# A DLRM tower with two cross layers: ids on all partitions, one-hots by tile, look-ups and picks between moment steps

## The edit

The host lays the ids of the small fields out by tile, and a DMA reads them onto all 128 partitions (`on_all`): tile 0 first on ACT's queue (512 KB in SBUF), the other three tiles last on that queue (1536 KB). `broadcast` is gone. DVE makes the one-hots from the loaded ids, one tile at a time into two buffers. The look-ups of tile 0 stand between the set-up products, its picks and `half_a` ahead of `low_terms`. The look-up of the next tile stands behind each moment step, its pick behind each `bands`. A step multiplies eight wide operands (128 columns of `prod`) and then eight narrow ones (77 columns), with a semaphore for each kind, and ACT evicts the wide banks first. Tile t+1's second `spread` stands before and after `relu2`, the first step of a tile no longer waits for `s_y`, and `keep_clock` is gone; 16 filler products stand in the set-up instead. The PSUM banks are dealt out anew.

```diff
--- before.py
+++ after.py
...
-WARM = 6
-FILL = 12
+WARM = 16
+FILL = 16
...
+FOLDS = DONE["fold"]
+HIGH = DONE["ctB"] + 4
+
+HOME = [RING[q % len(RING)] for q in range(DONE["ctB"])] + [0, 1, 2, 0] + [3, 4, 5, 7] + [0, 1, 2, 0]
+FREE = [max([p + 1 for p in range(q) if HOME[p] == HOME[q]], default=0) for q in range(len(SETUP))]
+
+BEHIND = {6: 0, 8: 1, FOLDS - 1: 2, FOLDS: 3, FOLDS + 1: 4, FOLDS + 2: 5}
...
-        placef = sb("placef", [len(SMALL), BATCH])
+        idb = sb("idb", [P, TILES, len(SMALL) * P], I32)
         place_of = sb("place_of", [P, 1], I32)
         placef_of = sb("placef_of", [P, 1])
-        onehot = sb("onehot", [P, len(SMALL), BATCH])
+        onehot = sb("onehot", [P, 2, len(SMALL) * P])
+        chunk_no = sb("chunk_no", [P, MAXC], I32)
...
-        picked = sb("picked", [P, 512])
+        picked = w1p[:, 0, 0:512]
         rows = [sb(f"rows{t}", [P, FIELDS, EMB]) for t in range(TILES)]
...
-        Z1, Z2 = bank[0], bank[7]
-        L1 = [bank[3], bank[4], bank[5], bank[7]]
-        L2, L3 = bank[0:2], bank[2]
-
-        ARRIVE = [[6, 7, 6, 7, 6, 7], [1, 2, 3, 4, 5, 1]]
...
-            def broadcast():
-
-                pe.wait_ge(s_place, 1)
-                for e in range(len(SMALL)):
-                    nc.tensor.matmul(bank[e][:], with_dims(ident[0:len(SMALL), e:e + 1], (0, P)), placef[:],
-                                     start=True, stop=True).then_inc(s_bc, 1)
-
-            def look_up(t, picks):
-
-                for pick in picks:
-                    e0, e1 = PICKS[pick]
-                    ps = bank[ARRIVE[t > 0][pick]]
-                    if t == 0 and pick >= 2:
+            def look_up(t, pick):
+
+                e0, e1 = PICKS[pick]
+                ps = arrive(t, pick)
+                if pick == 0:
+                    pe.wait_ge(s_oh, t + 1)
+                if t == 0:
+                    if pick == 0:
+                        pe.wait_ge(s_small, 16)
+                    if pick >= 2:
                         pe.wait_ge(s_pick, pick - 1)
-                    elif t and pick == 5:
-                        pe.wait_ge(s_pick, t * len(PICKS) + 1)
-                    for e in range(e0, e1):
-                        c = slice(SPLACE[e] - SPLACE[e0], SPLACE[e + 1] - SPLACE[e0])
-                        mm = nc.tensor.matmul(ps[:, c], onehot[:, e, t * P:(t + 1) * P],
-                                              small[:, SPLACE[e]:SPLACE[e + 1]], start=True, stop=True)
-                    mm.then_inc(s_em, 1)
+                else:
+                    pe.wait_ge(s_pick, t * len(PICKS) + pick)
+                for e in range(e0, e1):
+                    c = slice(SPLACE[e] - SPLACE[e0], SPLACE[e + 1] - SPLACE[e0])
+                    mm = nc.tensor.matmul(ps[:, c], onehot[:, t % 2, e * P:(e + 1) * P],
+                                          small[:, SPLACE[e]:SPLACE[e + 1]], start=True, stop=True)
+                mm.then_inc(s_em, 1)
 
...
-            def moments(t):
-                pe.wait_ge(s_pa, t + 1)
-                pe.wait_ge(s_diag, (t + 1) * LATE_PART)
-                pe.wait_ge(s_late, t + 1)
-                pe.wait_ge(s_pick, (t + 1) * len(PICKS))
-                for s in range(STEPS):
-                    b0 = 3 * (s % 2)
-                    if s == 1 and t:
-                        pe.wait_ge(s_h1, t * MT1)
-                    if s >= 2:
-                        pe.wait_ge(s_e0, t * STEPS + s - 1)
-                        pe.wait_ge(s_eg, t * STEPS + s - 1)
-                    for g in range(GSTEP):
-                        G = s * GSTEP + g
-                        if G % GPROD == 0:
-                            pe.wait_ge(s_pb, t * PRODS + G // GPROD + 1)
-                        m0 = bank[b0 + g // GBANK][:].rearrange("p (g r j) -> p g r j", g=GBANK, r=QUADS)
-                        m1 = bank[b0 + 2][0:M1, :].rearrange("p (g r j) -> p g r j", g=GSTEP, r=QUADS)
-                        nc.tensor.matmul(m0[:, g % GBANK, :, 0:JW], prod[:, G, 0:P], diag[:, G, :, :], start=True, stop=True)
-                        mm = nc.tensor.matmul(m1[:, g], prod[:, G, P:P + M1], diag[:, G, :, JLOW:], start=True, stop=True)
-                    mm.then_inc(s_mom, 1)
-
-            def z2_low():
-                for j in range(HALF):
+            def step(t, s):
+
+                b0 = 3 * (s % 2)
+                if s == 0:
+                    pe.wait_ge(s_pa, t + 1)
+                    pe.wait_ge(s_diag, (t + 1) * LATE_PART)
+                    pe.wait_ge(s_late, t + 1)
+                if s == 1:
+                    if t:
+                        pe.wait_ge(s_y, t)
+                    else:
+                        pe.wait_ge(s_sf, DONE["v1"])
+                if s >= 2:
+                    pe.wait_ge(s_e0, t * STEPS + s - 1)
+                for g in range(GSTEP):
+                    G = s * GSTEP + g
+                    if G % GPROD == 0:
+                        pe.wait_ge(s_pb, t * PRODS + G // GPROD + 1)
+                    m0 = bank[b0 + g // GBANK][:].rearrange("p (g r j) -> p g r j", g=GBANK, r=QUADS)
+                    mm = nc.tensor.matmul(m0[:, g % GBANK, :, 0:JW], prod[:, G, 0:P], diag[:, G, :, :], start=True, stop=True)
+                mm.then_inc(s_m0, 1)
+                if s >= 2:
+                    pe.wait_ge(s_e1, t * STEPS + s - 1)
+                    pe.wait_ge(s_eg, t * STEPS + s - 1)
+                for g in range(GSTEP):
+                    G = s * GSTEP + g
+                    m1 = bank[b0 + 2][0:M1, :].rearrange("p (g r j) -> p g r j", g=GSTEP, r=QUADS)
+                    mm = nc.tensor.matmul(m1[:, g], prod[:, G, P:P + M1], diag[:, G, :, JLOW:], start=True, stop=True)
+                mm.then_inc(s_m1, 1)
+
+            def z2_low(j0, j1):
+                for j in range(j0, j1):
                     nc.tensor.matmul(Z2[:, 0:P], v0[:, j, :], t0[:, j, :], start=j == 0, stop=False)
...
-            def keep_clock(t):
-
-                pe.wait_ge(s_turn[1], t + 1)
-                for _ in range(FILL):
-                    nc.tensor.matmul(bank[2][:, 0:P], ident[:], ident[:], start=True, stop=True)
-
-            broadcast()
             for q in range(DONE["ctB"]):
                 make(q)
-            pe.wait_ge(s_oh, len(SMALL))
-            pe.wait_ge(s_small, 16)
-            look_up(0, (0, 1))
+                if q in BEHIND:
+                    look_up(0, BEHIND[q])
+            pe.wait_ge(s_sf, FREE[DONE["ctB"]])
+            for _ in range(FILL):
+                nc.tensor.matmul(bank[0][:, 0:P], ident[:], ident[:], start=True, stop=True)
             for q in range(DONE["ctB"], DONE["v1"]):
                 make(q)
-            look_up(0, (2, 3, 4, 5))
-            pe.wait_ge(s_sf, DONE["v1"])
+            pe.wait_ge(s_sf, HIGH)
             pe.wait_ge(s_pad, 1)
             for t in range(TILES):
-                if t:
-                    pe.wait_ge(s_y, t)
-                if t == TILES - 1:
-                    keep_clock(t)
-                moments(t)
-                if t < TILES - 1:
-                    pe.wait_ge(s_e0, t * STEPS + 3)
-                    pe.wait_ge(s_eg, t * STEPS + 3)
-                    look_up(t + 1, (0, 1))
-                pe.wait_ge(s_e0, t * STEPS + STEPS)
-                pe.wait_ge(s_eg, t * STEPS + STEPS)
+                more = t < TILES - 1
+                for s in range(STEPS):
+                    step(t, s)
+                    if more:
+                        if s == 0 and t == 0:
+                            pe.wait_ge(s_sf, DONE["v1"])
+                        look_up(t + 1, s)
                 if t == 0:
+                    pe.wait_ge(s_e0, STEPS - 1)
+                    pe.wait_ge(s_e1, STEPS - 1)
+                    pe.wait_ge(s_eg, STEPS - 1)
                     for q in range(DONE["v1"], len(SETUP)):
                         make(q)
                     pe.wait_ge(s_sf, len(SETUP))
                     pe.wait_ge(s_vec, 32)
                     pe.wait_ge(s_wt, 48)
-                if t < TILES - 1:
-                    look_up(t + 1, (2, 3, 4))
-                z2_low()
-                if t < TILES - 1:
-                    look_up(t + 1, (5,))
-                z2_high()
+                pe.wait_ge(s_e0, (t + 1) * STEPS)
+                z2_low(0, 6)
+                if more:
+                    look_up(t + 1, 4)
+                z2_low(6, HALF)
+                if more:
+                    look_up(t + 1, 5)
+                z2_high(t)
                 if t == 0:
                     pe.wait_ge(s_z1w, 1)
+                pe.wait_ge(s_eg, (t + 1) * STEPS)
                 z1()
-                if t < TILES - 1:
-                    pe.wait_ge(s_pick, (t + 2) * len(PICKS))
...
+                          on_all(io["idt"], 1, TILES - 1)).then_inc(s_idb[1], 16)
 
...
                 for s in range(STEPS):
                     b0 = 3 * (s % 2)
-                    act.wait_ge(s_mom, t * STEPS + s + 1)
```

(173 more changed lines are left out.)

37 lines of the change are left out of this document (19 added, 18 removed).

## The computation

```python
def _cin_layer(x_prev, x0, W, b):
    return jnp.einsum('bik,bjk,hij->bhk', x_prev, x0, W) + b[None, :, None]
...
x1 = _cin_layer(inputs, inputs, W1, b1)      # W1: 128 x 26 x 26
x2 = _cin_layer(x1, inputs, W2, b2)          # W2: 128 x 128 x 26
res = jnp.concatenate([x1, x2], axis=1)
return jnp.sum(res, axis=-1)
...
e = jnp.stack([tbl_0[ids[:, 0]], tbl_1[ids[:, 1]], ..., tbl_25[ids[:, 25]]], axis=1)
z = _L0_rec_ref(e, L0_rec_W1, L0_rec_b1, L0_rec_W2, L0_rec_b2)
z = z.reshape(z.shape[0], -1)
h = jnp.concatenate([z, dense_ctx], axis=1)
h = jnp.maximum(h @ W_top1 + b_top1, 0.0)    # 272 -> 512
h = jnp.maximum(h @ W_top2 + b_top2, 0.0)    # 512 -> 256
y = h @ W_top3                               # 256 -> 1
```

## Where the time went without the edit

| | before |
| --- | --- |
| median of 3 runs | 200.53 us (198.76 to 203.16) |
| the profiled execution's own time | 202.43 us |
| its span in the trace | 200.6 us |
| PE busy | 175.5 us, 87% |
| DVE busy | 119.9 us, 60% |
| ACT busy | 73.2 us, 36% |
| POOL busy | 70.3 us, 35% |
| mean granted clock of PE | 0.94 |
| DMA | 6.63 MB |

### Profiler output for the unedited kernel

The page is one execution under the profiler, slowest core; times in us unless marked ns, Lnnn a source line. Parts: engine busy times, 40 slices in busy tenths (PEclk is TensorE's granted clock), DMA queues, the critical chain, the costliest instruction groups (busy, mean ns, idle before and its releaser), DMA issues.

```text
span 200.6 us, 3318 instructions
## 1 busy us (share of the span) xinstructions
PE 175.5 (87%) x1261; PEld 156.3 (78%) x1261; DVE 119.9 (60%) x390; ACT 73.2 (36%) x188; POOL 70.3 (35%) x79
## 2 busy tenths in 40 slices
PE   6999999790079989994999999679999989997995
PEld 5334999670079968993999899579989979987994
DVE  6445819979997875995042999903289990421000
ACT  2000576283304560435064313515431452642013
POOL 5343535755554555555555455550000000000000
PEclk9999999999559999998599999969999999997999
DMA  5993000000000000000000000000000000000000
GB/s 179 409 370 104 10 13 11 7 10 11 10 11 10 10 11 11 8 10 10 13 10 10 13 11 9 10 10 3 3 0 0 0 3 0 5 0 0 0 3 0
DMA packets 4354, 6.63 MB, mean 33 GB/s; under 512 B 1737, under 2 KB 3401, under 8 KB 4210
## 3 DMA queue, kind: packets, MB, share of 16 engines
q1 hardware_dynamic: 1410, 3.63, 5.2%
q0 software_dynamic: 2304, 1.18, 4.0%
q10 hardware_dynamic: 624, 1.60, 2.1%
HBM read 6.41 MB, written 0.00 MB: 32 GB/s over the span
## 4 chain that ended last, share of the span: by engine, by line
PE 65%; DVE 28%; issue 4%; ACT 3%; DVEq 0%
PE bank L330 19%; PE bank L331 9%; PE bank L263 7%; PE bank L336 5%; PE bank L295 5%; DVE folded L657 5%; PE bank L277 4%; DVE prod L785 4%; DVE prod L770 3%; PE bank L340 3%; DVE picked L593 3%; DVE prod L608 3%; DVE rows L598 2%; PE bank L343 2%; PE bank L372 2%
## 5 line engine op out<-in xcount | busy, mean ns | idle before, releaser
L248 POOL DMA_INDIRECT rows<-in_tbl_dram,idx x72 | 69.5, 965 | 63.8 <-DMA rows<-in_tbl_dram,idx 47.6
L330 PE MATMUL bank<-diag,prod 128*128 128x108 f32 x256 | 55.4, 316 | 15.7 <-DVE prod L785 13.3
L330 PEld LDWEIGHTS bank<-diag,prod 128*128 128x128 f32 x256 | 43.4, 213 | 16.7 <-issue 16.7
L646 DVE COPY t<-bank 13x128 f32<-13x128 f32 (+1 forms) x64 | 16.8, 263 | 39.3 <-PE bank L331 38.6
L331 PE MATMUL bank<-diag,prod 128*77 128x64 f32 x256 | 39.6, 239 | 0.0
L331 PEld LDWEIGHTS bank<-diag,prod 128*77 128x77 f32 x256 | 34.4, 163 | 0.0
L475 ACT COPY t<-bank 55x256 f32<-55x256 f32 (+2 forms) x48 | 14.1, 294 | 38.4 <-PE bank L331 38.1
L491 ACT ACTIVATE diag<-prod,quad 128x416 f32<-128x416 f32 (+1 forms) x32 | 17.0, 605 | 28.9 <-DVE prod L608 28.9
L277 PE MATMUL bank<-small,onehot 128*128 128x256 f32 (+1 forms) x64 | 17.9, 410 | 1.2 <-ACT v L453 0.8
L593 DVE TENSOR_TENSOR picked<-bank,chosen 128x320 f32<-128x320 f32 (+2 forms) x24 | 13.1, 547 | 5.3 <-PE bank L277 3.4
L336 PEld LDWEIGHTS bank<-t,v 128*128 128x128 f32 x104 | 13.8, 214 | 2.4 <-ACT t L483 2.0
(11 more groups left out here) (73 smaller groups left out, 207.5 us busy)
## 6 DMA issues: line engine op xcount, KB each, us to landing
rows<-in_tbl_dram,idx POOLq DMA_INDIRECT x72, 2.4
small<-in_small_dram SPq DMA_DIRECT2D x1, 1120.0 KB, 10.4
wt<-in_W_top_dram SPq DMA_DIRECT2D x2, 512.0 KB, 13.4
w2t<-in_w2t_dram ACTq DMA_DIRECT2D x1, 832.0 KB, 6.5
w2t<-in_w2t_dram SPq DMA_DIRECT2D x1, 832.0 KB, 7.8
w1t<-in_w1t_dram ACTq DMA_DIRECT2D x1, 640.0 KB, 12.7
w1p<-in_w1p_dram SPq DMA_DIRECT2D x1, 521.0 KB, 5.1
idx<-in_ids_dram ACTq DMA_DIRECT2D x1, 39.0 KB, 8.8
```

The lines of the kernel that those rows point to most:

```text
L248: pool.indirect_dma_start(rows[t][:, f, :], None, tables[f], bass.IndirectOffsetOnAxis(ap=idx[:, t, f:f + 1], axis=0)).then_inc(s_got[t][p ...
L330: nc.tensor.matmul(m0[:, g % GBANK, :, 0:JW], prod[:, G, 0:P], diag[:, G, :, :], start=True, stop=True)
```

## A guess before measuring

The set-up was taken to decide until 56.46 us, later mostly PE. From 200.5 us: set-up -9, between tiles -12.5, tile 0 +2, output -3, wide products -2, sum 176; stated 177 us, range 169 to 187.

## Timing with the edit

New time over old: 0.8895, so faster.

The changed kernel takes 177.81 us (median of 4 runs, 177.05 to 178.56) against 200.47 us (4 runs, 198.76 to 203.16) for the kernel before. The ratio is 0.8895, with a 95% interval of 0.8813 to 0.8977: 22.7 us less by the medians, 22 by the ratio. Ratios leave out the runs that lie over 1.5% above the fastest of their kernel, which the medians keep, so gains over the kernel before are taken from the ratios, one hundredth being 2.0 us. The profiled executions took 177.05 us, span 175.3, and 202.43 us, span 200.6; so the spans differ by 25.3 us, some 2.6 more than the medians. What follows splits the spans.

The account below looks back on a forecast made before the run.

Parts of the forecast that it names:

- The set-up: Set-up before the first moment step: that step was to start at 47.5 us instead of 56.46, minus 9 us.
- The start of the folds: In the set-up: without the broadcasts, folds start at 11 us instead of 18.86, 8 us earlier.
- the look-ups, picks and first field products ahead of the cross terms: In the set-up: tile 0's look-ups, picks and `half_a` fill DVE's wait for the folds, worth some 5 us more.
- Between tiles: Changes of tile: ending PE's 2.35 us idle and the low clock behind it gives 12.5 us over three changes.
- the third change: Third transition between tiles, which has fillers: 2.5 us, against about 5 us for each of the other two.
- DVE has the next products ready: Between tiles: with `spread` moved and look-ups between steps, DVE has the next products ready before PE ends its tail.
- Tile 0: First tile: gives back 2 us, as DVE has cross terms, picks and one-hots to do between its steps.
- The last tile: Output at the end: first 26 products took 4.80 us behind an eviction wait; evicting wide banks first saves 3 us.
- The eight wide products in a row: Moment steps: some 0.2 us saved in each of 16, 2 us after a discount for single look-up bank stalls.
- The feared way to a slower kernel: Ids delay weights and gathers by 14 us, one look-up bank stalls PE, clock 0.81: some 205 us; slower, chance 0.02.

## Looking back

### Why the prediction was right

The forecast was 177 us, within 169 to 187, and 177.81 was measured. The main cause of the outcome is the end of the pause between tiles: ACT had copied the second block of fields into the block-diagonal operand only after the whole dense tail, PE waited 2.35 us for it and then in most cases began the next tile at a lower granted clock, 0.50 in the first of them. With that copy moved around `relu2` in the old kernel (and the last layer's bank and wait with it, and the fillers gone), it took 10.0 us less, 189.0 us; with the copy alone moved back, the kernel after went from 177.8 to 189.9 us. That is about half of the whole gain of 22 to 22.7 us. Taking the broadcasts out alone gave 3.3 us by the ratio of its runs (0.3 to 6.3; 7.1 by the medians), and sorting the products and evictions of a step 3.6 us. These three, measured apart, add up to 17 to 19 us; the other 3 to 6 us are given to no part, and the first two parts are known to 2 or 3 us either way.

- The set-up was to end 9 us earlier; in the traces it ended 6.7 us earlier, and only 3.0 us (52.73 to 49.73) against an execution of the old set-up whose broadcasts ran at their faster pace. The start of the folds was right (forecast 11 us, 11.31 measured, for 18.86 before). What was mis-sized is the benefit of doing the look-ups, picks and first field products ahead of the cross terms. It is nil by the traces: with the broadcasts gone and the old order kept the first moment product came at 49.06 us, with the new order at 49.73. DVE has the same work in either order, and in the new one PE idles 7.86 us before the transposes, which then ran at a granted clock of 0.58 and took 5.6 us. With enough fillers they took 3.3 us, and the moment steps followed them 1.2 us sooner; the 1.35 us by which that kernel was faster is inside the interval of its runs.
- Between tiles the forecast was a pause of 2.35 us and 3 us of half clock, 5 us each for two changes of tile and 2.5 us for the third, which had fillers. The mechanism was right, and the size too in the sum. With filler products on PE ahead of every tile but the first, tile 1 went from 36.98 to 34.57 us although its closing pause grew by 0.8 us: the clock's part was 3.2 us. In tile 2 it was 1.7 us, less than forecast; the third change, a pause of 3.1 us with its fillers, was more than the 2.5.
- "DVE has the next products ready" was right, but it was so before as well, and the look-ups between the steps were not needed for it: with look-ups and picks left behind the steps, and only the copy moved, tile 1 took 31.75 us. The kernel with all of the change but the sorted steps took 32.0 us for the same tile.
- Tile 0 was to give back 2 us; this step failed. It became 2.9 us shorter (38.05 to 35.14). The pause at its end is 2.2 us of that, which the forecast had counted under the pauses; the other 0.7 stands where a loss of 2 was forecast. DVE's picks, one-hots and cross terms did hold PE, but only for 1.41 us in one place, against which stood sorted products and a start at full clock instead of 3.5 us at half.
- The last tile was to save 3 us by evicting the wide banks first. The wait of 1.83 us is nearly gone and the 13 products behind it (26 instructions) take 3.10 us instead of 4.80: 3.4 us together. Half of that is again the clock behind a pause, and it is not always lost: in the old kernel with only the broadcasts taken out, the same wait of 1.82 us was followed by 3.17 us.
- The eight wide products in a row were to save 0.2 us a step, 2 us in sum after a discount for stalls. It was 0.16 us a step, 2.6 us.
- The feared way to a slower kernel, 205 us, did not open: the folds started at 11.31 us with the ids loading beside the weights, and the granted clock was 1.00 in all four tiles.

That 177 and 177.81 are so close is in part luck: the terms that were too high and too low offset each other, the set-up 2.3 us too much, all tiles together 3.1 us too little, by the spans.

The Trainium skill, "TensorE: Matmul & The Clock Gate", section "HAM oscillation — how this bites in real kernels", describes a kernel whose every tile starts at the lower clock because PE waited before it. The traces agree for most tiles but not for each: behind a pause of 2.24 to 2.36 us the granted clock of the next 6 us was 0.50 to 0.72 in six cases and 1.00 in one, and between tiles it was 1.00 wherever the pause was filled or gone. The same page, section "Back-to-back issue gap", states that the spacing of products in a stream of weight loads and products is set by both. Here too the trace agrees: 16 instructions of 108 columns take 1.77 us, 0.111 us each, and 26 of 128 columns take 2.90 us, 0.112 each, with 128 columns of weights in both, while the narrow ones, 77 columns of weights and 64 moving, take 0.068 each (1.09 us for 16). So the weights set the pace of the wide products. Alternating wide and narrow ones only cost time, 3.02 us a step for 2.86.

### What to carry to other kernels

Look at what the engine that ends the chain waits for at a change of tile, and at the granted clock of the stretch behind it: here a copy of 1.94 us placed last on ACT cost about twice its length (12.0 us over three changes of tile), and there was idle time on the same engine a few instructions earlier that could hold it. An early start of work gave nothing here, as the engine that does it has the same sum of work before the same deadline; one part alone, put into the old kernel, shows that cheaply. Products of two weight widths were better sorted than interleaved, by 0.16 us in 3; only this pair of widths, 128 and 77, was tried.

### What the runs showed of the hardware

A pause of the same length did not always lower the clock. In the kernel before with only the ids by DMA, two pauses of 2.36 and 2.35 us stood ahead of tiles 1 and 2, behind the same tail of dense layers. The windows view of the 6 us behind each:

```profile
87.86:94.00 6.14, 6.14 (x64) 6.14 (x65) 1.25 (x5) 1.72 (x5) 3.54 (x5) 1.00 0.08 11
121.72:128.00 6.28, 6.28 (x34) 6.28 (x35) 0.42 (x2) 0.10 (x1) 2.82 (x3) 0.51 0.11 13
```

The first ran at 1.00 with 64 instructions on PE, the second at 0.51 with 34. In the kernel before, behind two pauses of 2.35 us, the two were 0.50 and 0.72:

```profile
94.51:100.50 5.99, 5.99 (x33) 5.99 (x33) 0.00 (x0) 0.00 (x0) 3.53 (x5) 0.50 0.06 11
131.49:137.50 6.01, 6.01 (x45) 6.01 (x46) 0.97 (x4) 1.05 (x4) 2.64 (x3) 0.72 0.07 11
```

So a pause is a risk with a price of up to about 3 us, and the price differs from pause to pause; that is likely one source of the spread of 5.7 us over the kernel before's runs, where the kernel after has 1.5.

The PEclk column does not tell all. The broadcasts of 512 columns ran at two paces under the same value. The weight loads of one stretch on the timeline, first of the kernel with the spread moved, then of the kernel before:

```profile
5.79 0.19 PEld L263 LDWEIGHTS bank<-placef,ident 8*128 8x128 f32 x1 [0.24 <-issue]
6.21 0.19 PEld L263 LDWEIGHTS bank<-placef,ident 8*128 8x128 f32 x1 [0.24 <-issue]
```

```profile
5.86 0.33 PEld L263 LDWEIGHTS bank<-placef,ident 8*128 8x128 f32 x1 [0.52 <-issue]
6.72 0.33 PEld L263 LDWEIGHTS bank<-placef,ident 8*128 8x128 f32 x1 [0.52 <-issue]
```

One load follows another after 0.42 us in the one and 0.86 us in the other, while PEclk is 1.00 from 5 to 7 us in both. Later on the pace of the first falls to that of the second, and there its granted clock does say half. From 8.55 us on its loads, too, stand 0.86 us apart. The window from 9 to 14 us of the kernel with the spread moved, then the same window of the kernel before:

```profile
9.00:14.00 5.00, 5.00 (x7) 1.97 (x6) 3.35 (x6) 0.00 (x0) 1.36 (x2) 0.50 1.02 386
```

```profile
9.00:14.00 5.00, 5.00 (x7) 1.99 (x6) 2.13 (x4) 0.00 (x0) 1.45 (x2) 1.00 1.02 386
```

Seven broadcast instructions in the same 5.00 us stand under 0.50 in the one and under 1.00 in the other. So the broadcasts of the kernel before most likely ran at half clock under a column that says full; no row proves it. The pace of a known instruction is worth setting beside the column. The pace of the broadcasts makes the set-up of the kernel before 3.3 to 3.7 us longer or shorter from one execution to another (first moment product at 56.46, 56.21 and 52.73 in three executions with the broadcasts), so what taking them out gains, 3.3 us by the ratio and 7.1 by the medians, depends on which pace they had.
